# Both normalisations of a transformer kernel moved to ScalarE, and two pieces of the middle stage moved to the experts' stage

## The chip, the core and the metric

One NeuronCore of a Trainium2 chip: TensorE (PE) with its weight loads (PEld), VectorE (DVE), ScalarE (ACT), GpSimd (POOL) and SyncE (SP), which issues transfers. The metric is the time of one execution on the device in microseconds; the median of several runs is compared.

## What is computed

Two layers over x of 8 x 256 tokens of width 128, and a context of 8 x 256 tokens of width 96:

```
x = x + L0_cross_attention(norm(x), ctx)     # 16 heads of 64
x = x + L0_experts(norm(x))                  # 8 experts, 256 wide, top 2 of 8, gated
x = x + L1_cross_attention(norm(x), ctx)     # 16 heads of 8, with its own norms
x = x + L1_ffn(norm(x))                      # fake-quantised gate, up and down products
```

norm(x) is (x - mean) / sqrt(var + eps) over the 128 features. For the experts: the softmax of the gate logits gives 8 scores a token, the two highest are kept and divided by their sum + 1e-9, and the outputs of the experts are added with these weights; an expert is `(a * sigmoid(b)) @ Wo + bo`, with a, b the halves of `z @ W1 + b1`.

## The kernel before

Tokens are 16 tiles of 128 rows (t, or r in the experts' stage). Each engine has its own hand-written instruction order; semaphores join them. Products of 16-bit halves stand in for 32-bit ones: a value is copied into a high half by ScalarE, and VectorE writes the rest as the low half. The program is three blocks, and all engines meet at the end of each.

The **first block** is the first attention and isn't touched.

The **middle block** (line 836 on) runs 23 steps `i`. TensorE in step i turns the attention outputs of tile i (L844) and four rows of expert weights (L852, steps 3 to 10), projects tile i-1 (L860), turns the normalised tile i-3 (L871) and forms the gate logits of tile i-4 (L877 to L879); keys and values of the second attention are formed in steps 12 to 15 (L919, L927). ScalarE empties the banks: L938 twice a step, L958 for the weights' high half, L966 for the tile's, L975 for the logits, and the softmax's exponential for four tiles at a time (L944). VectorE: L1043 (weights' low half), L1060 (the normalisation of tile i-2, one instruction with mean and rstd as per-partition operands), L1065, L1068, L1070 (add the projection, moments), L1078 (low half), L1084 (a bias that L852 of the next step waits for), and the routes. GpSimd raises the variance to -1/2 (L1018). A *route* is what turns the scores of four tiles, a *group*, into weights: `route_part` with parts 0 to 10, part 0 in front of the exponential (L780, L782), parts 1 to 6 behind it (L787 to L825), parts 7 to 10 a multiple of a bias added to each of the four tiles (L830). Of the four groups (GATES = 4) the first three are routed wholly in this block and the last gets only part 0 there; its other ten parts stand in the experts' stage at the places of LATE_PARTS. SyncE waits for the keys' halves and issues 12 transfers (L1145) that place them, head by head, into a masked array k_mask.

The **last block** (line 1305 on) begins with the experts' stage: 16 tiles r of 8 experts e. TensorE makes three products an expert (L1316 to L1318) into one of four banks, and waits with expert e for the product of expert e-4 to be read. ScalarE takes the sigmoid (L1540, two buffers: e waits for the product of e-2), VectorE multiplies (L1711), GpSimd adds up the experts (L1966, L1969, L1973, L1978). One tile later TensorE turns the sum (L1338), ScalarE copies it (L1551), TensorE projects it (L1352), VectorE adds it to x and takes moments (L1741 to L1750), GpSimd L1984 gives rstd. Two tiles later VectorE normalises (L1731 at e = 5), TensorE turns (L1360), ScalarE copies (L1562), and for every second tile the queries are formed (L1345, L1556, L1736) and placed by SyncE (L1203). From tile 12 on the second attention's maxima (L1386, L1779) are woven in; the same block goes on with that attention and the last network.

Of the kernel before, what the change touches and what calls it, by code (L numbers as in the profile page):

```python
# [50 lines left out]
def cross_ffn_network(nc, x, ctx_tok, ctx_t, l0_wq_t, l0_wk_t, l0_wv, l0_wo, l0_bo, f0_wg, f0_w1, f0_b1,  # L51
                      f0_wo_t, f0_bo, l1_qw, l1_qb, l1_kw, l1_kb, l1_vw, l1_vb, l1_g, l1_b, l1_tg, l1_tb,
                      f1_cx, f1_cd, f1_wg, f1_wu, f1_wd, out):
    with ExitStack() as ctx:
# [716 lines left out]
        def route_part(dve, n, part):  # L771
            four = slice(4 * n, 4 * n + 4)
            p, r, e_sum, e_inv, c_sum = prob[:, four, :], rank[:, four, :], esum[:, four], einv[:, four], csum[:, four]
            at_start = 15 * n

# [60 lines left out]
        with nc.Block() as block:  # L836
            @block.tensor
            def _(pe):
                for i in range(LAST):
# [27 lines left out]
                    if 0 <= t < NT:  # L867
                        pe.wait_ge(z1_ready, t + 1)
# [62 lines left out]
            def _(act):  # L931
                for i in range(LAST):
                    t = i
                    if 2 <= t < NT:
                        act.wait_ge(o_t_done, t + 1)
                        wait(act, y1_done, t - 1)
                        for half, bank in enumerate((o_front, o_back)):
                            nc.scalar.activation(o_t[t % 2][half],  # L938
                                                 bank[:, :].rearrange("p (c q) -> p c q", c=4), ACT.Copy).then_inc(o_t_read, 1)
                    n = (i - ROUTE_AT - 1) // 4  # L940
# [23 lines left out]
                    if 0 <= t < NT:  # L964
                        act.wait_ge(z1t_done, t + 1)
                        nc.scalar.activation(zt_hi[:, P * t:P * t + P], z_bank[:, 0:P], ACT.Copy).then_inc(z1_hi_ready, 1)  # L966
# [70 lines left out]
            def _(dve):  # L1037
                nc.vector.memset(z1[:, :, D - 1:D], 1.0)
                for i in range(LAST):
# [16 lines left out]
                    t = i - LAG_Z  # L1056
                    if 0 <= t < NT:
                        dve.wait_ge(rs1, t + 1)
                        wait(dve, z1t_done, t - 1)
                        nc.vector.tensor_scalar(z1[:, t % 2, 0:D - 1], xres[:, t, 0:D - 1], mv[:, t, 0:1],  # L1060
                                                rstd[:, t:t + 1], ALU.subtract, ALU.mult).then_inc(z1_ready, 1)
# [14 lines left out]
                    if 0 <= t < NT:  # L1076
                        dve.wait_ge(z1_hi_ready, t + 1)
                        nc.vector.tensor_tensor(zt_lo[:, P * t:P * t + P], z_bank[:, 0:P], zt_hi[:, P * t:P * t + P],  # L1078
                                                ALU.subtract).then_inc(z1_lo_ready, 1)
# [47 lines left out]
                    if 0 <= n < GATES - 1 or n == GATES - 1 and stage == 0:  # L1127
# [7 lines left out]

            @block.sync
            def _(sp):
                sp.wait_ge(keys_filled, 2 * GT)
                sp.wait_ge(k_hi_ready, NT // 4)
                for a in range(3):  # L1140
                    if a == 2:
                        sp.wait_ge(k_lo_ready, NT // 4)
                    half = (k_hi, k_hi, k_lo)[a]
                    for j in range(4):
                        sp.dma_start(k_mask[ROWS * j + DH1 * a:ROWS * j + DH1 * a + DH1, j % 2, :, :],  # L1145
# [982 lines left out]
```

## Time and profile before

| | |
|---|---|
| three runs | 559.2, 560.2, 560.54 us (median 560.2) |
| the profiled execution | 558.7 us, of which the span is 557.0 |
| busy share of the span | PE 89%, VectorE 86%, ScalarE 72%, GpSimd 60% |
| TensorE's mean granted clock | 0.954 of full |
| middle block | 222.0 to 297.7 us of the span |
| experts' stage | 297.7 to 401.7 us |

Busy time is what an engine spends in instructions; waits are idle time in front of an instruction, put down to the one that ended last. A row of the timeline gives start and duration in us, the engine, the line of the kernel, the operation with its output and inputs, and in brackets the idle time in front and what ended it.

### The profile page before, as it was taken

What the parts mean: (1) busy time and instruction counts of PE and PEld (TensorE: products, weight loads), DVE (VectorE), ACT (ScalarE), POOL (GpSimd) and SP (SyncE); (2) the same over time, 40 slices, a digit from 0 to 9 for tenths busy, and PEclk for the clock granted to TensorE, in tenths of its full rate; (3) what the DMA queues carried; (4) which work ended last, traced back from release to release, by engine and by line L of the source; (5) the groups of instructions that cost most, each with busy time, mean ns of one, the idle gap of its engine ahead of it and who ended that gap; (6) DMA issues with size and microseconds to landing.
All of it is one profiled execution on the core that took longest, in us unless ns stands there. A gap on an engine that the chain in (4) does not pass through costs nothing. (4 is left out here: it accounts for less than half of the span.)

```text
span 557.0 us, 15382 instructions
## 1 busy us (share of the span) xinstructions
PE 496.7 (89%) x5609; PEld 320.4 (58%) x5610; DVE 481.1 (86%) x1158; ACT 398.8 (72%) x863; POOL 335.7 (60%) x407
## 2 busy tenths in 40 slices
PE   3998999999999997998886999999989999999523
PEld 1556888888888876988772455555423333334203
DVE  4798999999999997858976999998888999997687
ACT  4898999999999995456443555555548888887843
POOL 2696888888888888556742788788644111113111
PEclk9999999999999999999997999999959999999775
DMA  9100000000113110000015300000000000000002
GB/s 218 51 3 1 8 7 8 3 14 8 41 41 86 33 46 17 2 0 2 2 18 59 40 5 19 18 17 18 15 6 14 12 6 3 2 4 1 0 0 76
DMA packets 13839, 12.85 MB, mean 23 GB/s; under 512 B 5115, under 2 KB 11270, under 8 KB 13670
## 3 DMA queue, kind: packets, MB, share of 16 engines
q1 hardware_dynamic: 13766, 11.88, 9.3%
q8 instruction: 45, 0.74, 0.6%
q14 instruction: 28, 0.23, 0.1%
HBM read 7.55 MB, written 1.05 MB: 15 GB/s over the span
## 5 line engine op out<-in xcount | busy, mean ns | idle before, releaser
L517 POOL TENSOR_TENSOR p_lo<-p,p_hi 128x512 f16<-128x512 f32 x123 | 142.2, 1157 | 24.8 <-ACT p L419 21.0
L1586 ACT ACTIVATE arena_v<-wide 128x512 f32<-128x512 f32 x128 | 76.3, 599 | 16.2 <-PE wide L1406 14.0
L1779 DVE TENSOR_REDUCE neg_max<-wide 128x2 f32<-128x512 f32 x128 | 84.2, 684 | 2.9 <-PE wide L1386 1.4
L417 ACT ACTIVATE p_hi<-wide 128x512 f16<-128x512 f32 x128 | 76.5, 598 | 11.2 <-PE wide L350 7.6
L534 DVE TENSOR_REDUCE neg_max<-wide 128x4 f16<-128x1024 f32 x64 | 78.3, 1224 | 4.6 <-PE wide L328 0.3
L1540 ACT ACTIVATE arena_v<-wide 128x256 f32<-128x256 f32 x128 | 49.0, 384 | 44.8 <-PE wide L1318 25.3
L419 ACT ACTIVATE p<-wide 128x512 f32<-128x512 f32 x128 | 77.1, 602 | 0.0
L1711 DVE SCALAR_TENSOR_TENSOR arena_o<-arena_v,gate,wide 128x256 f32<-128x256 f32 x128 | 58.5, 477 | 11.5 <-ACT arena_v L1540 9.2
L369 PE MATMUL wide<-arena_v,p_hi 128*128 128x65 f16 x512 | 54.6, 195 | 3.3 <-POOL p_lo L517 3.3
L373 PE MATMUL wide<-arena_v,p_lo 128*128 128x65 f16 x512 | 54.5, 194 | 0.0
L371 PE MATMUL wide<-arena_v,p_hi 128*128 128x64 f16 x512 | 54.4, 193 | 0.0
L1316 PE MATMUL wide<-arena_v,zt_halves 128*128 128x512 f16 x128 | 49.2, 385 | 4.8 <-PEq L836 3.0
L1386 PE MATMUL wide<-arena_o,arena_v 64*128 64x256 f16 x256 | 52.5, 289 | 1.0 <-DVE neg_max L1779 1.0
L2022 POOL TENSOR_TENSOR xres<-xres,y_norm 128x64 f32<-128x64 f32 x32 | 10.3, 320 | 70.3 <-DVE y_norm L1790 70.3
L1406 PE MATMUL wide<-arena_v,arena_o 64*128 64x256 f16 x256 | 51.0, 282 | 0.1
L369 PEld LDWEIGHTS wide<-arena_v,p_hi 128*128 128x128 f16 x512 | 46.7, 97 | 5.3 <-issue 2.9
L1317 PE MATMUL wide<-arena_v,zt_halves 128*128 128x512 f16 x128 | 49.0, 383 | 0.0
L1318 PE MATMUL wide<-arena_v,zt_halves 128*128 128x512 f16 x128 | 49.0, 383 | 0.0
L546 DVE TENSOR_TENSOR qk_lo<-wide,qk_hi 128x512 f16<-128x512 f32 x64 | 44.0, 687 | 5.6 <-ACT qk_hi L425 5.6
L371 PEld LDWEIGHTS wide<-arena_v,p_hi 128*128 128x128 f16 x512 | 47.1, 98 | 0.7
L373 PEld LDWEIGHTS wide<-arena_v,p_lo 128*128 128x128 f16 x512 | 47.0, 97 | 0.0
L1420 PE MATMUL wide<-arena_v,v_stage 128*32 128x256 f32 x512 | 41.3, 395 | 0.2 <-ACT arena_v L1586 0.2
(317 smaller groups left out, 1375.2 us busy)
## 6 DMA issues: line engine op xcount, KB each, us to landing
shift_rows<-neg_max_t SPq DMA_DIRECT2D x128, 0.5 KB
arena_v<-in_f_w SPq DMA_DIRECT2D x8, 256.0 KB, 2.9
arena_o<-ctx_halves SPq DMA_DIRECT2D x12, 128.0 KB
arena_v<-arena_o SPq DMA_DIRECT2D x96, 16.0 KB
out<-xres SPq DMA_DIRECT2D x4, 256.0 KB, 2.2
arena_o<-in_ctx_t SPq DMA_DIRECT2D x1, 768.0 KB, 5.8
xres<-in_x SPq DMA_DIRECT2D x1, 768.0 KB, 10.2
arena_v<-in_ctx_tok SPq DMA_DIRECT2D x4, 192.0 KB, 2.6
```

The lines of the kernel that those rows point to most:

```text
L369: nc.tensor.matmul(dst, p_hi[:, ring, at:at + P], v_hi[:, tile, h, :], start=(k == 0), stop=False)
L371: nc.tensor.matmul(dst[:, 0:DH0], p_hi[:, ring, at:at + P], v_lo[:, tile, h, :], start=False, stop=False)
L373: last = nc.tensor.matmul(dst, p_lo[:, ring, at:at + P], v_hi[:, tile, h, :], start=False, stop=(k == QT - 1))
L417: nc.scalar.activation(p_hi[:, s % RING, cols], score_bank[s % 2][:, cols], ACT.Exp, scale=SCALE0)
L419: nc.scalar.activation(p32[:, s % 2, cols], score_bank[s % 2][:, cols], ACT.Exp, scale=SCALE0).then_inc(p32_ready, 1)
L517: nc.gpsimd.tensor_tensor(p_lo[:, s % RING, cols], p32[:, s % 2, cols], p_hi[:, s % RING, cols], ALU.subtract).then_inc(lo_ready, 1)
L534: nc.vector.tensor_reduce(neg_max[:, g, 0:8].rearrange("p (r j q) -> p r j q", r=2, j=2)[:, :, pp, :], max_bank[:, :].rearrange("p (r q k) ...
L1386: last = nc.tensor.matmul(max_home(s)[:, S * q:S * q + S], q_mix[rows, g, at + P * q:at + P * q + P], k_mask[rows, s % 2, g, at:at + S], s ...
L1406: last = nc.tensor.matmul(score_bank[s % 2][:, S * k:S * k + S], k_mask[rows, s % 2, g, at + P * k:at + P * k + P], q_mix[rows, g, at:at + ...
L1586: nc.scalar.activation(p1[:, s % RING1, :], score_bank[s % 2][:, :], ACT.Exp, scale=SCALE1).then_inc(p1_ready, 1)
L1711: nc.vector.scalar_tensor_tensor(glu[:, e, :], sig[:, e % 2, :], gate[:, bass.ds(k * 2 + r, 1), e:e + 1].rearrange("p a b -> p (a b)"), h_ ...
L1779: nc.vector.tensor_reduce(neg_max1[:, g, QT * j:QT * j + QT], max_home(s)[:, :].rearrange("p (q k) -> p q k", q=QT), AX.X, ALU.max, negate ...
```

## The change

Both normalisations of full tiles move from VectorE to ScalarE and become two instructions: mean - x (Identity with a pointer bias and scale -1), then times rstd (Copy with a pointer scale). The sign is turned back where the turned tile is copied out (scale -1), the constant column is -1 instead of 1, and the low half uses a fused multiply and subtract. In the second case the last two tiles stay on VectorE, with a memset of the column in front. The third group's parts 1 to 6 run on VectorE ahead of the experts' first tile, its parts 7 to 10 behind the third expert of the first tile; the last group's part 1 comes one expert later. The keys' twelve transfers are issued by SyncE at the start of the last block. The turned second-normalised tiles go into the banks' old weight buffers (o_t) instead of the keys' place, as the keys are now read later, so that ScalarE's wait for k_placed goes.

```diff
@@ -772,6 +772,10 @@
             at_start = 15 * n
+            if n == GATES - 2 and part > 0:
+                at_start += 1
+            if n == GATES - 1 and part == 0:
+                at_start = 15 * (GATES - 2) + 1
@@ -865,7 +869,7 @@
                     if 0 <= t < NT:
-                        pe.wait_ge(z1_ready, t + 1)
+                        pe.wait_ge(z1_ready, 2 * t + 2)
                         pe.wait_ge(wg_shifted, 3)
@@ -937,6 +941,16 @@
                                                  bank[:, :].rearrange("p (c q) -> p c q", c=4), ACT.Copy).then_inc(o_t_read, 1)
+                    t = i - LAG_Z
+                    if 0 <= t < NT:
+                        act.wait_ge(mv1, t + 1)
+                        wait(act, z1t_done, t - 1)
+                        nc.scalar.activation(z1[:, t % 2, 0:D - 1], xres[:, t, 0:D - 1], ACT.Identity, bias=mv[:, t, 0:1],
+                                             scale=-1.0).then_inc(z1_ready, 1)
+                        act.wait_ge(z1_ready, 2 * t + 1)
+                        act.wait_ge(rs1, t + 1)
+                        nc.scalar.activation(z1[:, t % 2, 0:D - 1], z1[:, t % 2, 0:D - 1], ACT.Copy,
+                                             scale=rstd[:, t:t + 1]).then_inc(z1_ready, 1)
                     n = (i - ROUTE_AT - 1) // 4
@@ -963,7 +977,8 @@
                         act.wait_ge(z1t_done, t + 1)
-                        nc.scalar.activation(zt_hi[:, P * t:P * t + P], z_bank[:, 0:P], ACT.Copy).then_inc(z1_hi_ready, 1)
+                        nc.scalar.activation(zt_hi[:, P * t:P * t + P], z_bank[:, 0:P], ACT.Copy,
+                                             scale=-1.0).then_inc(z1_hi_ready, 1)
                     if i == 1:
@@ -1035,7 +1050,7 @@
             def _(dve):
-                nc.vector.memset(z1[:, :, D - 1:D], 1.0)
+                nc.vector.memset(z1[:, :, D - 1:D], -1.0)
                 for i in range(LAST):
@@ -1053,12 +1068,6 @@
                         nc.vector.tensor_copy(slot_fill[:, :, :], slot_ones[:, :].unsqueeze(2).to_broadcast([P, 2, 2]))                            .then_inc(rows_ones, 1)
-                    t = i - LAG_Z
-                    if 0 <= t < NT:
-                        dve.wait_ge(rs1, t + 1)
-                        wait(dve, z1t_done, t - 1)
-                        nc.vector.tensor_scalar(z1[:, t % 2, 0:D - 1], xres[:, t, 0:D - 1], mv[:, t, 0:1],
-                                                rstd[:, t:t + 1], ALU.subtract, ALU.mult).then_inc(z1_ready, 1)
                     t = i - LAG_PROJECT
@@ -1075,8 +1084,9 @@
                         dve.wait_ge(z1_hi_ready, t + 1)
-                        nc.vector.tensor_tensor(zt_lo[:, P * t:P * t + P], z_bank[:, 0:P], zt_hi[:, P * t:P * t + P],
-                                                ALU.subtract).then_inc(z1_lo_ready, 1)
+                        nc.vector.scalar_tensor_tensor(zt_lo[:, P * t:P * t + P], z_bank[:, 0:P], -1.0,
+                                                       zt_hi[:, P * t:P * t + P], ALU.mult,
+                                                       ALU.subtract).then_inc(z1_lo_ready, 1)
                     n = i - W1_AT + 1
@@ -1124,7 +1134,7 @@
-                    if 0 <= n < GATES - 1 or n == GATES - 1 and stage == 0:
+                    if 0 <= n < GATES - 2 or GATES - 2 <= n < GATES and stage == 0:
                         for part in ROUTE_PARTS[stage]:
@@ -1132,18 +1142,6 @@
                                                 k_hi[:, 512 * n:512 * n + 512], ALU.subtract).then_inc(k_lo_ready, 1)
-
-            @block.sync
-            def _(sp):
-                sp.wait_ge(keys_filled, 2 * GT)
-                sp.wait_ge(k_hi_ready, NT // 4)
-                for a in range(3):
-                    if a == 2:
-                        sp.wait_ge(k_lo_ready, NT // 4)
-                    half = (k_hi, k_hi, k_lo)[a]
-                    for j in range(4):
-                        sp.dma_start(k_mask[ROWS * j + DH1 * a:ROWS * j + DH1 * a + DH1, j % 2, :, :],
-                                     half[ROWS * j:ROWS * j + ROWS, :]).then_inc(k_placed, 16)
@@ -1160,7 +1158,11 @@
         rstd_x2 = sb1("rstd_x2", [P, 2])
-        z2_t = ctx_halves[:, :].bitcast(F32)
+        z2_t = [half for two in o_t for half in two]
+
+        def z2_turned(columns, at):
+
+            return z2_t[at // 4].rearrange("p c q -> p (c q)")[:, P * (at % 4):P * (at % 4) + columns]
@@ -1342,7 +1344,7 @@
                     pe.wait_ge(z2t_read, 2 * n + 2)
-                    nc.tensor.matmul(q_bank[:, 0:S], q_arr[:, :], z2_t[:, S * n:S * n + S], start=True,
+                    nc.tensor.matmul(q_bank[:, 0:S], q_arr[:, :], z2_turned(S, QT * n), start=True,
                                      stop=True).then_inc(q_done, 1)
@@ -1354,7 +1356,10 @@
                 def second_back(t):
-                    pe.wait_ge(z2_ready, t + 1)
+                    if t < NT - 2:
+                        pe.wait_ge(z2_ready, 2 * t + 2)
+                    else:
+                        pe.wait_ge(last_mixed, 3 + t - NT + 3)
                     wait(pe, q_lo_ready, t // 2)
@@ -1541,6 +1546,8 @@
                             mixes_out(r - 1)
+                        if has(k, r - LAG_Z2) and e == AT_NORMAL:
+                            normal(r - LAG_Z2)
                         if queries_at(k, r) and e == AT_QUERIES:
@@ -1551,15 +1558,25 @@
+                def normal(t):
+                    p = t % 2
+                    act.wait_ge(spread_2, 2 * t + 2)
+                    wait(act, z2t_done, t - 1)
+                    nc.scalar.activation(z2[:, p, 0:D - 1], xres[:, t, 0:D - 1], ACT.Identity, bias=mv_x2[:, p, 0:1],
+                                         scale=-1.0).then_inc(z2_ready, 1)
+                    act.wait_ge(z2_ready, 2 * t + 1)
+                    act.wait_ge(rs2, t + 1)
+                    nc.scalar.activation(z2[:, p, 0:D - 1], z2[:, p, 0:D - 1], ACT.Copy,
+                                         scale=rstd_x2[:, p:p + 1]).then_inc(z2_ready, 1)
+
                 def query_high(n):
...
                 def second_out(t):
-                    if t == 0:
-                        act.wait_ge(k_placed, 192)
                     act.wait_ge(z2t_done, t + 1)
-                    nc.scalar.activation(z2_t[:, P * t:P * t + P], q_bank[:, S:S + P], ACT.Copy).then_inc(z2t_read, 1)
+                    nc.scalar.activation(z2_turned(P, t), q_bank[:, S:S + P], ACT.Copy,
+                                         scale=-1.0 if t < NT - 2 else 1.0).then_inc(z2t_read, 1)
@@ -1671,8 +1688,8 @@
-                LATE_PARTS = [(0, 5), (1, 3), (2, 4), (4, 4), (5, 3), (6, 4), (7, 4), (8, 4), (9, 4), (10, 4)]
-                nc.vector.memset(z2[:, :, D - 1:D], 1.0)
+                LATE_PARTS = [(0, 6), (1, 3), (2, 4), (4, 4), (5, 3), (6, 4), (7, 4), (8, 4), (9, 4), (10, 4)]
+                nc.vector.memset(z2[:, :, D - 1:D], -1.0)
@@ -1712,29 +1729,31 @@
                                                            ALU.mult).then_inc(glu_ready, 1)
+                            if (r, e) == (0, 2):
+                                for part in range(7, 11):
+                                    route_part(dve, GATES - 2, part)
                             if (r, e) in LATE_PARTS:
...
                                 step(0, r - NT + 4 - LEAD_MAX)
-                        if has(k, r - LAG_Z2) and e == AT_NORMAL:
-                            normal(r - LAG_Z2)
                         if queries_at(k, r) and e == AT_QUERIES:
...
-                def normal(t):
-                    p = t % 2
-                    dve.wait_ge(rs2, t + 1)
-                    wait(dve, z2t_done, t - 1)
-                    nc.vector.tensor_scalar(z2[:, p, 0:D - 1], xres[:, t, 0:D - 1], mv_x2[:, p, 0:1], rstd_x2[:, p:p + 1],
-                                            ALU.subtract, ALU.mult).then_inc(z2_ready, 1)
-
                 def query_low(n):
...
                                             ALU.subtract).then_inc(q_lo_ready, 1)
+
+                def normal(t):
+                    p = t % 2
+                    dve.wait_ge(rs2, t + 1)
+                    dve.wait_ge(z2t_done, t - 1)
+                    nc.vector.memset(z2[:, p, D - 1:D], 1.0)
+                    nc.vector.tensor_scalar(z2[:, p, 0:D - 1], xres[:, t, 0:D - 1], mv_x2[:, p, 0:1], rstd_x2[:, p:p + 1],
+                                            ALU.subtract, ALU.mult).then_inc(last_mixed, 1)
@@ -1745,6 +1764,7 @@
                     dve.wait_ge(spread_2, 2 * t + 1)
+                    wait(dve, z2_ready, 2 * t - 2)
                     nc.vector.bn_aggr(mv_x2[:, p, :], stats2[:, p, :]).then_inc(spread_2, 1)
@@ -1836,6 +1856,8 @@
                         nc.vector.reciprocal(clip_sig[:, :], clip_sig[:, :]).then_inc(clip_ready, 1)
+                for part in range(1, 7):
+                    route_part(dve, GATES - 2, part)
                 for r in range(NT):
@@ -2044,6 +2066,12 @@
             def _(sp):
+                sp.wait_ge(keys_filled, 2 * GT)
+                for a in range(3):
+                    half = (k_hi, k_hi, k_lo)[a]
+                    for j in range(4):
+                        sp.dma_start(k_mask[ROWS * j + DH1 * a:ROWS * j + DH1 * a + DH1, j % 2, :, :],
+                                     half[ROWS * j:ROWS * j + ROWS, :]).then_inc(k_placed, 16)
                 sp.wait_ge(slots_filled, GT)
...
                     for n in range(12):
```

## Rows read from the trace of the kernel before

**Rows 1.** us; busy us of PE, PEld, DVE, ACT, POOL in three stretches; TensorE clock
```profile
222.00:297.70 75.70, 62.95 (x529) 57.54 (x529) 60.35 (x233) 34.88 (x91) 41.30 (x62) 0.95 0.06 8
297.70:401.70 104.00, 101.93 (x511) 53.24 (x511) 90.61 (x247) 58.52 (x164) 80.37 (x91) 0.99 0.13 22
...
290.00:297.70 7.70, 0.95 (x11) 0.74 (x11) 6.25 (x28) 1.10 (x6) 0.79 (x2) 0.74 0.53 61
```

**Rows 2.** waits, 220 to 298 and then 297.7 to 405: total us, times, longest
```profile
DVE arena_v L1043 <- ACT arena_v L958: 7.4, 5, 2.6
...
PE wide L871 <- DVE zt_halves L1078: 4.4, 4, 1.4
...
PEld wide L1316 <- DVE arena_o L1711: 6.4, 12, 1.3
```

**Rows 3.** timeline, end of the middle block: start, us, engine, line
```profile
288.34 8.53 SPq L1145 DMA_DIRECT2D arena_o<-ctx_halves  x12
...
290.10 0.18 DVE L1070 BATCH_NORM_AGGREGATE mv<-stats 128x2 f32<-128x6 f32 x1
...
290.37 0.18 DVE L787 TENSOR_REDUCE arena_v<-arena_v 128x4 f32<-128x32 f32 x1
...
290.67 0.57 POOL L1018 TENSOR_TENSOR rstd<-var_eps,minus_half 128x1 f32<-128x1 f32 x1
...
291.70 0.34 DVE L1060 TENSOR_SCALAR z<-xres,mv,rstd 128x127 f32<-128x127 f32 x1
...
294.18 0.28 DVE L1078 TENSOR_TENSOR zt_halves<-wide,zt_halves 128x128 f16<-128x128 f32 x1
...
295.17 1.16 DVE L830 SCALAR_TENSOR_TENSOR xres<-fbo_bc,arena_v,xres 128x128 f32<-128x128 f32 x4
...
296.69 0.23 ACT L944 ACTIVATE arena_v<-arena_v 128x32 f32<-128x32 f32 x1 [1.72 <-DVE arena_v L782]
...
297.75 0.59 PE L1316 MATMUL wide<-arena_v,zt_halves 128*128 128x512 f16 x1 [2.99 <-PEq L836]
```

**Rows 4.** groups of ScalarE's instructions by form, 222 to 557: busy us, mean ns
```profile
L966 ACT ACTIVATE zt_halves<-wide 128x128 f16<-128x128 f32 x16 | 4.4, 277 | 15.3 <-PE wide L871 15.3
...
L1642 ACT ACTIVATE zt_halves<-arena_v 128x512 bf16<-128x512 f32 x3 | 1.8, 624 | 0.5 <-DVE arena_v L1869 0.4
...
L1638 ACT ACTIVATE arena_v<-arena_v,x_inv 128x512 f32<-128x512 f32 x2 | 1.3, 714 | 0.9 <-DVE x_inv L1854 0.9
L1540 ACT ACT_TABLE_LOAD x1 | 1.3, 1283 | 0.8 <-PEq L836 0.8
```

**Rows 5.** line 1060: ns least, median, most
```profile
L1060 DVE TENSOR_SCALAR z<-xres,mv,rstd x16: 326/336/1033, 227.8 to 291.7; 128x127 f32<-128x127 f32 x16
```

**Rows 6.** timeline, step 6 of the middle block
```profile
243.45 0.62 ACT L958 ACTIVATE arena_v<-wide 128x512 f16<-128x512 f32 x1
...
244.10 0.69 DVE L1043 SCALAR_TENSOR_TENSOR arena_v<-wide,arena_v 128x512 f16<-128x512 f32 x1 [2.62 <-ACT arena_v L958]
```

**Rows 7.** timeline, the experts' first tiles
```profile
299.64 0.48 DVE L1711 SCALAR_TENSOR_TENSOR arena_o<-arena_v,gate,wide 128x256 f32<-128x256 f32 x1 [1.80 <-ACT arena_v L1540]
...
304.24 1.27 POOL L1969 TENSOR_TENSOR arena_o<-arena_o 128x512 f32<-128x512 f32 x1
...
304.43 1.12 DVE L791 TENSOR_TENSOR arena_v<-arena_v 128x32 f32<-128x32 f32 x1
...
320.46 0.39 PE L1316 MATMUL wide<-arena_v,zt_halves 128*128 128x512 f16 x1 [0.77 <-DVE arena_o L1711]
```

**Rows 8.** timeline, tile 4 of the experts' stage
```profile
330.42 0.38 ACT L1540 ACTIVATE arena_v<-wide 128x256 f32<-128x256 f32 x1 [0.82 <-DVE arena_o L1711]
...
330.50 0.87 DVE L1711 SCALAR_TENSOR_TENSOR arena_o<-arena_v,gate,wide 128x256 f32<-128x256 f32 x2
```

**Rows 9.** timeline, the experts' last tile
```profile
400.72 0.39 ACT L1540 ACTIVATE arena_v<-wide 128x256 f32<-128x256 f32 x1 [0.26 <-PE wide L1318]
...
401.14 0.48 DVE L1711 SCALAR_TENSOR_TENSOR arena_o<-arena_v,gate,wide 128x256 f32<-128x256 f32 x1 [0.17 <-ACT arena_v L1540]
```

## Prediction

> **What bounds the kernel now.** I read the profile in the order in which the change meets it: the two stages it edits, who waits for whom in each, and then the places where one stage hands over to the next. The change touches only the middle stage (projection, first normalisation, gate; 222.0 to 297.7) and the experts' stage (297.7 to about 401.7). In the middle stage TensorE is busy for 63 of 75.7 us and VectorE for 60; in the experts' stage TensorE is busy for 101.9 of 104 and ScalarE for only 58.5 [rows 1]. So VectorE and TensorE share the bound, and ScalarE has room on average. In the last 7.7 us of the middle stage TensorE has 0.95 us of work: there a chain sets the end.
>
> The waits say which engine is late for which. TensorE waits for VectorE's low halves (L1078) 4.4 us; VectorE waits 7.4 us for ScalarE's copies at L958, five times [rows 2]. So ScalarE, with half of its time free, is late at five places of the middle stage, and more work ahead of L958 is not free there. In the experts' stage TensorE's weight loads wait twelve times, 6.4 us, for VectorE's products (L1711).
>
> **The stage's end.** The last tile is added and has its moments at 290.10, GpSimd has its rstd at 291.24, but VectorE takes L1060 only at 291.70, behind the third group's parts 1 and 2, and L1078 of that tile only at 294.18, behind parts 3 to 5. Then come part 6 and the four L830, the last group's maximum (L780, 296.25), and ScalarE's exponential at 296.69, over at 296.92. SyncE issues the twelve key transfers from 288.34 to 296.87, so it ends in the same moment. The next stage starts 0.8 us later [rows 3]. Either edit alone, routes or keys, would leave the other one to hold the stage; the change moves both.
>
> **Part 1, the end of the middle stage: -2.35 us.** With the route parts gone, I lay out the chain again from the same rows: moments 290.28, rstd 291.24, ScalarE's second step 291.30 to 291.65. TensorE can't turn the tile before the low half of the tile before it (L1078) is out; ScalarE's high half of that tile now queues behind the second step, until about 291.9, so that low half ends near 292.2 and the last turn starts at 292.4, no sooner than in the trace. The gain is after it: high half 292.7, low half 293.05 instead of 294.18, and the gate products, logits, L780 and L782 follow as they did after 294.18 and the routes, giving the exponential at 294.34 instead of 296.69. That is 2.35. If ScalarE's two steps come 0.7 late it is 1.6; if nothing queues it is 2.7.
>
> **Part 2, the first normalisation on ScalarE: +0.35 us.** A copy of 128 columns takes 277 ns (L966). The same shape with a per-partition operand isn't in the trace; L1638 (pointer scale, 512 columns) takes 714 where L1642 (none) takes 624, so one step is 277 + 90 = 367 ns. The second waits for the first and overlaps with what follows by some 0.1, so ScalarE's queue grows by about 0.7 us a tile [rows 4]. VectorE loses L1060, median 336 ns, and its next instruction comes 0.25 us sooner [rows 5]. Bounds of the ScalarE price: 0.5 (two 277s that overlap) and 1.0.
> Now the eight steps with a W1 unit, step by step. At step 6 ScalarE reaches L958 at 243.45 straight behind its other copies, VectorE waits 2.62 us for it [rows 6] and comes to L1084 at 245.88, just when TensorE is ready for L852 at 246.10. The ScalarE steps sit ahead of L958 there: +0.70 - 0.25 = +0.45 on the path. Step 3 is the same with a wait of 0.66: +0.62 by VectorE's own order; step 4: no wait for ScalarE, -0.25; steps 5 and 7: nothing, because TensorE's own 4 us of work hides it; step 8: +0.27. That is +1.1 by step 8. In steps 9 to 11 VectorE is busy without a break and TensorE waits for it, so three removed L1060 give back 0.75. From step 12 to 15 TensorE works without a break and VectorE's relief is hidden. Sum +0.35. Both ends: full price at the five waits, 5 x 0.45 - 0.75 = +1.5; and nothing lost, with 0.75 and one blocked L1060 (1,033 ns against 336 [rows 5]) gained, -1.4.
> The changed L1078 (one more constant) and the minus signs cost nothing: same operands, same shapes, hidden in the same queue slots.
>
> **Part 3, routes of the third group in the experts' stage: +2.0 us.** At the stage's start VectorE has nothing to do for 1.9 us: ScalarE loads its table (1.28 us) and the first product is at 299.64 [rows 4, 7]. Parts 1 to 6 now stand there. In the middle stage, without neighbours, they ran from 290.37 to 295.17 [rows 3]; less 0.45 in which L1060 stood among them, 4.35 us. So the first product is at +4.5 instead of +1.94 us from the stage's start. Products then run back to back, 0.49 each, which wins back the 1.55 us that VectorE had waited until the sixth; the four L830 (1.1 us, after the third product) and the last group's part 1, now one expert later, follow. The first product of the second tile lands at +10.75 instead of +8.75: 2.0 us late. From 303.6 to 323.9 VectorE has no idle time at all, and TensorE's wait at 320.46 is for it [rows 7], so nothing absorbs the delay. Bounds: 1.2 if GpSimd doesn't block part 1, 2.5 if TensorE's clock, at 1.2 GHz at the stage's start (the first L1316 took 0.59 us, a later one 0.39 [rows 3, 7]), comes back later than it did.
> Who blocks whom matters here: L791 takes 0.19 us alone and 1.12 next to GpSimd's L1969 [rows 7]. The Trainium skill, "SBUF — State Buffer" (Who interferes with whom), says why: a VectorE instruction with two SBUF inputs and a GpSimd instruction that reads SBUF exclude each other for their whole length. By that rule, moving routes next to GpSimd's mixes is dear, and parts 1 to 6 go free only because GpSimd's first mix waits for the fourth product; the trace agrees.
> Keys: twelve issues of 0.66 to 0.73 us move from the end of one stage to the start of the next, where SyncE waits for queries for tens of us and the keys are first read at tile 12. Nothing is queued behind them that is due before tile 4. Cost 0; if they were late, they would show before L1386.
>
> **Part 4, the second normalisation: -0.25 us.** In every second tile up to the tenth a VectorE chain makes TensorE wait one tile later. Taking L1731 (0.25) out of it moves L1711 of the seventh expert, but the eighth needs its sigmoid (330.42 to 330.80), which needs the sixth's product, so it can start at 330.84 instead of 330.89 [rows 8]. Five tiles x 0.05 = 0.25. If the whole 0.25 came through it would be 1.25. On ScalarE the 0.7 us stand between the sixth and seventh sigmoid, which has that slack.
>
> **Part 5, the end of the experts' stage: +0.35 us.** In the last tile there is no slack: sigmoid 400.08, sigmoid 400.72, product 401.14 [rows 9]. Two steps of 0.37 after the mix copy put the sigmoids at 400.55 and 400.85 and the last product at 401.40: +0.26. The memset in front of the last-but-one tile's normalisation, on the path now, is +0.09. The last two tiles stay on VectorE. Bounds 0 and 0.8.
>
> **Sum**, against the profiled execution (558.7 us, span 557.0): -2.35 + 0.35 + 2.0 - 0.25 + 0.35 = +0.1, so 558.8. It lies 1.5 us under the median of the three runs; carried over to that median, 560.3.
>
> **The rivals.**
> A, the relief of VectorE is worth more (faster): the second normalisation's whole 0.25 comes through in five tiles (-1.0 more) and part 1 of the last group isn't blocked (-0.8), or the W1 steps lose nothing (-0.35). Sum -2.0, 558.2 us. For it: TensorE's twelve waits for VectorE in the experts' stage [rows 2]. Against it: the sigmoid that waits for the product before it.
> B, ScalarE becomes late in the W1 steps (slower): each of the five waits of rows 2 grows by 0.45 and step 3's by more, nothing damped, +1.5 instead of +0.35, and the high halves queue behind the second step at the stage's end (0.75 of the gain lost). Sum +2.0, 562.2 us. It decides when a ScalarE normalisation costs over 0.9 us. Rows 2 speak for it; TensorE's own 4 us a step speak against it. The Trainium skill, "ScalarE: Activation LUTs" (Rules for kernel authors), has adds and multiplies on VectorE rather than ScalarE; by that rule this is the outcome. The trace agrees on the price (367 ns twice against 336 once) and shows where ScalarE has room.
> C, the change doesn't do what it says: a new function on ScalarE brings table loads, 1.28 us each [rows 4], at each alternation. Thirty would be +38, 598 us. Copies stand among exponentials and sigmoids now without one, which speaks against it.
>
> **How the numbers follow.** No measurable change 0.45, A 0.32, B 0.20, C 0.02, else 0.01. About 0.3% (1.7 us) is what a measurement of this kernel can tell from none. Predicted 560.3 us. The even case has its own range 558.6 to 561.8; with A and B the bounds of the five parts give 557.4 to 562.4. Faster 0.32, same 0.45, slower 0.23.
>
> **What would show it.** The middle stage ends some 2 us sooner after its start; its exponential follows L782 directly. The first L1711 is 4.5 us after the first L1316, and VectorE is without a break until tile 3. VectorE's wait for L958 grows from 7.4. The prediction is wrong if the second tile's first product is under 1.2 us late, if table loads are over four, or if the stage at L1386 and after changes.

## The result, and the profile after

The changed kernel takes 557.45 us in the median of six runs (556.75 to 559.6) where the kernel before takes 560.59 (559.2 to 561.17): a ratio of 0.9963, 95% interval [0.9948, 0.9978], 1.2 to 2.9 us faster. A second comparison gave 557.25 against 560.31 us, 0.9945 [0.9933, 0.9958]. The forecast was no measurable change at 560.3 us. The gain is small, and both intervals exclude "no change". The two medians of the first comparison are 3.1 us apart, which is more than its interval says, and the record doesn't show why; so the size of the gain is known only as 1.2 to 3.8 us. One execution each of 595, 708 and 940 us, in the comparisons of the experiments below, was in a slow state and is left out.

The profiled execution of the changed kernel is its slowest, 559.6 us with a span of 557.9; the one of before had been among its fastest. The two spans differ by +0.9 us, against the medians. So the two profiles can't be subtracted as a whole. What can be compared are pieces between fixed marks. First the two stages, with the columns of [rows 1]; here the middle stage begins at 222.06 and ends at 296.08 us.

```profile
222.06:296.08 74.02, 64.32 (x529) 58.77 (x530) 49.84 (x197) 45.25 (x124) 41.05 (x62) 0.94 0.01 1
296.08:400.60 104.52, 101.88 (x504) 52.48 (x505) 90.52 (x250) 65.18 (x190) 79.43 (x90) 0.98 0.17 27
```

VectorE is 10.5 us less busy in the middle stage and ScalarE 10.4 us more, for a stage that is 1.7 us shorter; the experts' stage is 0.5 us longer. ScalarE's prices, answering to [rows 4] (line, tile, form and count; busy us, mean ns of one; idle in front):

```profile
L952 ACT ACTIVATE z<-z,rstd 128x127 f32<-128x127 f32 x16 | 6.4, 401 | 2.6 <-POOL rstd L1033 2.1
L948 ACT ACTIVATE z<-xres,mv 128x127 f32<-128x127 f32 x16 | 6.4, 401 | 2.6 <-DVE mv L1079 2.6
...
L980 ACT ACTIVATE zt_halves<-wide 128x128 f16<-128x128 f32 x16 | 4.4, 274 | 5.9 <-PE wide L875 5.7
...
L1545 ACT ACT_TABLE_LOAD x1 | 1.3, 1283 | 0.3 <-PEq L840 0.3
```

A step takes 401 ns where 367 were estimated: 127 ns more than the copy of a turned tile, not 90. That copy reads another kind of operand (a bank) and writes 16 bits, so the share of the pointer alone isn't isolated. Table loads behind 222 us are three, as before. The end of the middle stage, answering to [rows 3]:

```profile
291.19 0.18 DVE L1079 BATCH_NORM_AGGREGATE mv<-stats 128x2 f32<-128x6 f32 x1
...
292.43 0.40 ACT L952 ACTIVATE z<-z,rstd 128x127 f32<-128x127 f32 x1 [0.62 <-POOL rstd L1033]
...
293.47 0.45 PE L875 MATMUL wide<-ident,z 128*128 128x128 f32 x1 [1.41 <-DVE zt_halves L1087]
...
294.26 0.29 DVE L1087 SCALAR_TENSOR_TENSOR zt_halves<-wide,zt_halves 128x128 f16<-128x128 f32 x1 [0.94 <-ACT zt_halves L980]
...
295.55 0.23 ACT L958 ACTIVATE arena_v<-arena_v 128x32 f32<-128x32 f32 x1 [0.48 <-DVE arena_v L786]
296.03 6.42 SPq L2073 DMA_DIRECT2D arena_o<-ctx_halves  x9
296.05 1.28 ACT L1545 ACT_TABLE_LOAD   x1 [0.27 <-PEq L840]
...
296.08 0.59 PE L1318 MATMUL wide<-arena_v,zt_halves 128*128 128x512 f16 x1 [1.23 <-PEq L840]
```

From the last moments to the exponential it is now 4.36 us (291.19 to 295.55) instead of 6.59 (290.10 to 296.69), and from there to the experts' first product 0.53 instead of 1.06. The experts' first tile, answering to [rows 7]:

```profile
300.42 0.19 DVE L829 TENSOR_TENSOR gate<-arena_v 128x32 f32<-128x32 f32 x1
300.53 1.47 DVE L1728 SCALAR_TENSOR_TENSOR arena_o<-arena_v,gate,wide 128x256 f32<-128x256 f32 x3
301.91 1.14 DVE L834 SCALAR_TENSOR_TENSOR xres<-fbo_bc,arena_v,xres 128x128 f32<-128x128 f32 x4
302.96 1.86 DVE L1728 SCALAR_TENSOR_TENSOR arena_o<-arena_v,gate,wide 128x256 f32<-128x256 f32 x4
...
304.15 0.38 PE L1318 MATMUL wide<-arena_v,zt_halves 128*128 128x512 f16 x1
...
305.16 1.02 DVE L795 TENSOR_TENSOR arena_v<-arena_v 128x32 f32<-128x32 f32 x1
```

The first L1728 comes 4.45 us after the stage's first product (4.5 forecast). TensorE reaches the second tile after 8.07 us (296.08 to 304.15), against 6.54 in the profile before.

### The profile page after: what moved, and what is told of

Its sections match the earlier page's. It is cut to its first block and busy times, and to the rows that moved or that the text cites. A ratio compares the mean times of both kernels' runs of the same rounds, so it can differ in the third digit from the quotient of the medians.

```text
span 557.9 us, 15457 instructions
## 1 busy us (share of the span) xinstructions
PE 500.3 (90%) x5610; PEld 321.3 (58%) x5610; DVE 471.4 (84%) x1130; ACT 416.8 (75%) x923; POOL 335.9 (60%) x407
## 5 line engine op out<-in xcount | busy, mean ns | idle before, releaser
L1728 DVE SCALAR_TENSOR_TENSOR arena_o<-arena_v,gate,wide 128x256 f32<-128x256 f32 x128 | 57.6, 477 | 12.2 <-ACT arena_v L1545 8.4
## 6 DMA issues: line engine op xcount, KB each, us to landing
xres<-in_x SPq DMA_DIRECT2D x1, 768.0 KB, 10.4
```

The lines of the kernel that those rows point to most:

```text
L1728: nc.vector.scalar_tensor_tensor(glu[:, e, :], sig[:, e % 2, :], gate[:, bass.ds(k * 2 + r, 1), e:e + 1].rearrange("p a b -> p (a b)"), h_ ...
```

## The experiments

Each profile is cut at the same marks: the additions of the projection to x of tiles 1 and 15 in the middle stage (L1065 before), the experts' first product, their second and last tile, the second attention's first exponential. All pieces are in us. "Full clock back" is how long after the experts' first product the granted clock rose from 0.50 to 1.00. What lies ahead of tile 1 isn't in the pieces: that addition comes at 228.07 to 230.06 us in the six profiles of the kernel before (mean 228.85), and at 229.86 and 229.27 in the two of the changed kernel.

| kernel | ratio to before, 95% | tile 1 to 15 | to the experts | full clock back | first tile | tiles 1 to 15 | last tile to exponential | rest |
|---|---|---|---|---|---|---|---|---|
| before, profile 1 | | 60.69 | 8.31 | 2.75 | 6.54 | 90.31 | 19.76 | 142.59 |
| before, mean of 6 | | 60.74 | 8.31 | 3.71 | 7.00 | 90.34 | 19.71 | 142.62 |
| changed | 0.9963 [0.9948, 0.9978] | 60.68 | 5.54 | 3.62 | 8.07 | 90.48 | 19.82 | 143.38 |
| changed, again | 0.9945 [0.9933, 0.9958] | 60.77 | 5.38 | 3.58 | 8.06 | 90.49 | 18.94 | 142.57 |
| norms_only | 0.9996 [0.9987, 1.0005] | 60.66 | 8.33 | 5.98 | 8.12 | 90.16 | 19.91 | 143.08 |
| moves_only | 0.9973 [0.9963, 0.9984] | 60.81 | 4.98 | 3.73 | 8.07 | 90.58 | 19.74 | 143.42 |
| first_norm_only | 0.9999 [0.9987, 1.001] | 60.75 | 8.33 | 2.68 | 6.47 | 90.32 | 19.87 | 142.45 |
| second_norm_only | 1.0001 [0.9991, 1.0012] | 60.70 | 8.34 | 3.76 | 7.01 | 90.29 | 19.83 | 142.53 |
| routes_stay | 0.9988 [0.9975, 1.0] | 60.66 | 7.74 | 4.59 | 7.43 | 90.21 | 19.54 | 142.92 |
| keys_stay | 1.0025 [1.0013, 1.0037] | 60.68 | 8.31 | 4.35 | 8.06 | 90.48 | 19.82 | 142.47 |
| before_filled | 0.9974 [0.9961, 0.9988] | 60.71 | 8.32 | never fell | 5.18 | 90.31 | 20.17 | 142.77 |
| after_filled | 0.9975 [0.9965, 0.9986] | 60.65 | 5.83 | (below) | 8.89 | 90.09 | 20.33 | 142.66 |
| after_filled_twice | 0.9924 [0.991, 0.9937] | 60.68 | 5.83 | (below) | 8.94 | 90.07 | 18.63 | 141.00 |
| after_filled_tail | 0.9921 [0.9906, 0.9937] | 60.66 | 5.38 | 3.49 | 8.07 | 90.43 | 18.64 | 141.00 |

**The change in halves.** norms_only has both normalisations on ScalarE and leaves routes and keys where they were; moves_only is the reverse.

```diff
# norms_only, against the changed kernel
-            if n == GATES - 2 and part > 0:
-                at_start += 1
...
-                    if 0 <= n < GATES - 2 or GATES - 2 <= n < GATES and stage == 0:
+                    if 0 <= n < GATES - 1 or n == GATES - 1 and stage == 0:
```

> Both normalisations on ScalarE, routes and keys left where they were. The prediction's walk gives +0.35 (weight steps), -0.25 (tiles 2 to 10) and +0.35 (last tile): +0.5 us against before. The rival, relief of VectorE that comes through, gives -1.0 to -2.0 us. A third, that the gain comes from TensorE's clock being granted for longer, gives a mean clock in the runs that is higher than before's wherever the time is lower.

> Routes of the third group and the keys' transfers in the experts' stage, both normalisations on VectorE as before. The prediction's parts 1 and 3 give -2.4 + 2.0: -0.4 us. If the move carries the measured gain of the whole change it gives -3 us; the middle block then ends 2 to 3 us sooner and the experts' stage loses under 1.

The normalisations alone change nothing that can be measured; the moves alone give a gain whose interval overlaps that of the first comparison (1.5 us of ratio against 2.1), but not that of the second (3.1). The third idea of the expectation, a clock granted for longer, doesn't explain the gain of moves_only: its mean granted clock is 0.953 over nine runs, as in the kernel before (0.953 over 33). It may have a part in the rest of the changed kernel's gain, where the mean clock is 0.956 over five runs against 0.953 over nine in the second comparison. The pieces say how: moves_only takes 3.33 us off the stretch ahead of the experts and gives 1.07 back in the first tile and 0.24 in the others, against the mean of six.

**One normalisation at a time.** In each, the other normalisation, the routes and the keys are as before.

```diff
# first_norm_only, against the kernel before
-                        pe.wait_ge(z1_ready, t + 1)
+                        pe.wait_ge(z1_ready, 2 * t + 2)
...
+                        nc.scalar.activation(z1[:, t % 2, 0:D - 1], xres[:, t, 0:D - 1], ACT.Identity, bias=mv[:, t, 0:1],
+                                             scale=-1.0).then_inc(z1_ready, 1)
...
-                        nc.vector.tensor_scalar(z1[:, t % 2, 0:D - 1], xres[:, t, 0:D - 1], mv[:, t, 0:1],
-                                                rstd[:, t:t + 1], ALU.subtract, ALU.mult).then_inc(z1_ready, 1)
```

> Only the first normalisation on ScalarE. Prediction: +0.35 us. Relief of VectorE: -0.75 or better. ScalarE late at the weight steps: +1.5.

> Only the second normalisation on ScalarE, the last two tiles on VectorE. Prediction: -0.25 + 0.35 = +0.1 us. Relief that comes through in five tiles: -0.9 us.

Both are level with the kernel before. Inside the middle stage the first one is not level all the way. These are the additions to x of tiles 1, 7, 11 and 15 in the timeline of the kernel before, and then in first_norm_only:

```profile
228.75 0.29 DVE L1065 TENSOR_TENSOR xres<-wide,xres 128x128 f32<-128x128 f32 x1
...
253.38 0.28 DVE L1065 TENSOR_TENSOR xres<-wide,xres 128x128 f32<-128x128 f32 x1
...
272.95 0.28 DVE L1065 TENSOR_TENSOR xres<-wide,xres 128x128 f32<-128x128 f32 x1
...
289.44 0.29 DVE L1065 TENSOR_TENSOR xres<-wide,xres 128x128 f32<-128x128 f32 x1 [0.21 <-PE wide L860]
```

```profile
228.35 0.29 DVE L1070 TENSOR_TENSOR xres<-wide,xres 128x128 f32<-128x128 f32 x1 [0.91 <-PE wide L860]
...
253.70 0.28 DVE L1070 TENSOR_TENSOR xres<-wide,xres 128x128 f32<-128x128 f32 x1
...
270.97 0.28 DVE L1070 TENSOR_TENSOR xres<-wide,xres 128x128 f32<-128x128 f32 x1
...
289.09 0.29 DVE L1070 TENSOR_TENSOR xres<-wide,xres 128x128 f32<-128x128 f32 x1 [0.46 <-PE wide L860]
```

Counted from tile 1, tile 7 is 0.72 us late (25.35 against 24.63), tile 11 is 1.58 us early (42.62 against 44.20), and tile 15 is where it was (60.74 against 60.69). Between them tiles 8, 9 and 10 are 0.46 and 0.22 us late and 0.03 early. So the steps with expert weights lose 0.72, and the next three, in which VectorE is the late one, give back 0.25 each, 0.75 in all: the account is level at tile 10. The lead of tile 11 is gone by tile 13, as TensorE works without a break there (kernel before, columns of [rows 1]):

```profile
274.00:289.40 15.40, 15.40 (x130) 13.82 (x128) 12.29 (x42) 8.19 (x20) 9.23 (x14) 1.00 0.01 2
```

**One of the two moves left out.**

```diff
# keys_stay, against the changed kernel: the middle block has its SyncE part again
+            @block.sync
+            def _(sp):
+                sp.wait_ge(keys_filled, 2 * GT)
...
+                        sp.dma_start(k_mask[ROWS * j + DH1 * a:ROWS * j + DH1 * a + DH1, j % 2, :, :],
# routes_stay, against the changed kernel
-                for part in range(1, 7):
-                    route_part(dve, GATES - 2, part)
```

> The changed kernel with the third group's routes back in the middle block (keys' transfers stay late). If both pieces held the end of the middle block, the block ends where it did before (8.3 us behind the last tile's addition) and the time is that of norms_only, 0 to -0.3 us against before. If the keys alone held it, it ends 2.8 us sooner.

> The changed kernel with the keys' transfers back in the middle block (routes stay late). If both pieces held the end, the block ends with SyncE's twelfth issue, 8 us behind the last tile's addition, the routes' cost at the experts' start remains, and the time is 0 to +2 us against before. If the routes alone held it, it is as fast as the change, -2 us.

keys_stay is slower than the kernel before. SyncE holds the block's end alone, and the moved routes are paid for nothing. Its timeline:

```profile
289.33 8.54 SPq L1155 DMA_DIRECT2D arena_o<-ctx_halves  x12
...
295.44 0.23 ACT L958 ACTIVATE arena_v<-arena_v 128x32 f32<-128x32 f32 x1 [0.48 <-DVE arena_v L786]
...
298.75 0.58 PE L1330 MATMUL wide<-arena_v,zt_halves 128*128 128x512 f16 x1 [4.00 <-PEq L840]
```

The exponential is as early as in the changed kernel, but the next block's first product starts 0.88 us after SyncE's last issue (297.87). In the kernel before this distance is the same (296.87 to 297.75, [rows 3]), so there SyncE had been the last, by 0.5 us: the exponential ends at 296.92, and 0.30 us behind it, the distance seen in the changed kernel, would be 297.22. routes_stay shows the same from the other side: without the keys in the way its stretch shrinks by 0.57 us (8.31 to 7.74), and the product follows the exponential at 0.54 us, as in the changed kernel.

**What sets the first tile.** Of the ten profiles without the moved routes (without filling), the first tile's length goes with the return of the full clock, for instance 2.68 and 6.47, 2.75 and 6.54, 3.60 and 6.93, 3.96 and 7.12, 4.31 and 7.30, 4.59 and 7.43, 5.98 and 8.12 us; each us later costs half a us. With them (five profiles) it is 8.06 or 8.07 at every return from 3.49 to 4.35; no later return was seen with them. The windows show why (columns of [rows 1]; the clock is the third number from the end); the kernel before, then norms_only:

```profile
297.75:300.50 2.75, 2.75 (x7) 0.98 (x8) 0.54 (x2) 1.63 (x2) 0.00 (x0) 0.50 0.53 61
300.50:304.29 3.79, 3.79 (x19) 1.67 (x18) 2.57 (x7) 2.30 (x6) 1.32 (x2) 1.00 0.48 54
```

```profile
297.12:303.10 5.98, 5.98 (x15) 2.07 (x16) 1.75 (x5) 2.78 (x5) 0.00 (x0) 0.50 0.49 56
303.10:305.24 2.14, 2.14 (x12) 0.96 (x11) 1.36 (x5) 1.15 (x3) 1.32 (x2) 1.00 0.58 61
```

TensorE is busy for every us of the first tile in both: it is the bound, at 1.2 GHz for the first part and 2.4 GHz behind it, after a stage's end with 0.95 us of work in 7.7 [rows 1]. To test this, before_filled and after_filled add TensorE products whose results nobody reads to the end of the middle stage.

```diff
# before_filled, against the kernel before; after_filled has 4, 5 and 5
+                    filler = {17: 4, 18: 5, 19: 10}.get(i, 0)
+                    if i == 17:
+                        pe.wait_ge(o_t_read, 2 * NT)
+                    for _ in range(filler):
+                        nc.tensor.matmul(o_front[:, :], zt_hi[:, 0:P], zt_hi[:, 0:512], start=True, stop=True)
```

> Before, with 19 extra products on TensorE (their result is read by nobody) in the gap at the end of the middle block. Theory of the clock: what VectorE's late start costs depends on how long TensorE still runs at 1.2 GHz behind the gap. With the gap filled the clock stays at 2.4 GHz, the experts' first tile takes under 6.2 us instead of 6.5 to 8.1, and the time is 0.5 to 2 us under before. Rival, that VectorE and ScalarE's table load set the first tile: no change.

> The change, with 14 extra products on TensorE in the same gap. Theory of the clock: the first tile stays at 8.0 us, as VectorE sets it, so filling wins nothing over the change (-2 to -3 us against before) and the change is worth only 0.7 us between the two filled kernels. Rival, that the clock also holds the changed kernel's first tile: 1 us or more faster than the change.

before_filled keeps the full clock across the gap, its first tile takes 5.18 us, and it is 0.26% faster than the kernel before. after_filled is no faster than before_filled (558.55 and 558.51 us), so between two filled kernels nothing is left of the change's gain: 5.18 us against 8.89 in the first tile is 3.7 us, more than the 2.5 won ahead of it. (The tile takes 8.89 and not 8.07; the clock, held over the gap, fell later, inside the tile:)

```profile
295.01:301.20 6.19, 3.97 (x18) 1.67 (x19) 5.63 (x22) 2.86 (x6) 0.00 (x0) 1.00 0.42 58
301.20:304.60 3.40, 3.40 (x10) 1.16 (x8) 3.21 (x10) 1.34 (x4) 2.08 (x2) 0.50 0.55 58
```

**The profiles again, and what was still open.** The kernel before was profiled five more times, the changed kernel once more and timed.

> The kernel before, profiled again. If the experts' first tile of the kernel before depends on when TensorE's full clock comes back (it lasted 6.54 us with the clock back 2.75 us after the stage's first product), it comes between 6.5 and 8.1 us here, later return, longer tile; stretch from tile 15's first product to the experts' first 8.3 us. If the 6.54 us is a property of the kernel, as the prediction took it, it comes at 6.5 again.

> As the run ahead of it, once more: by the first theory the first tile's length follows the clock's return (about 7.0 us at a return after 3.8 us, 8.1 us after 6.0 us); by the second it is 6.5 us again.

> The kernel before, profiled a fourth time, to see one of its slower executions in pieces. Theory: its pieces that VectorE's order sets don't move (8.3 us ahead of the experts' stage, 90.3 us for tiles 1 to 15); the first tile takes 6.5 to 8.1 us with the clock's return, and any time above 559 us lies in it and in the half-clock stretches of the other gaps. Rival: a slower execution is slower all over, and the pieces above are longer too.

> As the run ahead of it: the fixed pieces 8.3 and 90.3 us again, the first tile between 6.5 and 8.1 us.

> As the two runs ahead of it. Over all profiles of the kernel before the mean first tile should be about 7.2 us, so that the moved routes cost 0.9 us on average where 2.0 us were predicted.

> The changed kernel again. Theory: the first tile lasts 8.0 to 8.1 us wherever the clock comes back, as VectorE sets it; the stretch ahead of the experts' stage lasts 5.5 us; the ratio to the kernel before is 0.996 (0.995 to 0.998). Rival (the first difference was chance among the clock's stretches): the ratio's interval holds 1.

The first tile came out at 6.93, 7.12, 7.30, 7.04 and 7.06 us. The profile on which the prediction rests, at 6.54, is the shortest of six; the mean is 7.00. The slowest execution (560.88 us) has the same fixed pieces as the others, 8.30 and 90.36 us; it isn't slower all over. The stretch from the last tile to the program's end is 162.3 us in all six (162.27 to 162.37), and 163.2 and 161.5 in the two of the changed kernel.

**A faster version.** after_filled_twice adds products to both gaps, the second one being the drained tail of the experts' stage; after_filled_tail to the second alone:

```diff
# after_filled_tail, against the changed kernel (10 products in the tail, and 1 in each of six early maxima)
+                def filler(n):
+                    for _ in range(n):
+                        nc.tensor.matmul(h_bank[0][:, :], zt_hi[:, 0:P], zt_hi[:, 0:512], start=True, stop=True)
...
+                    pe.wait_ge(glu_ready, NT * E)
+                    filler(3)
                     mixes_back(NT - 1)
```

> The changed kernel with products whose results nobody reads at the end of the middle block and in the drained tail of the experts' stage. Theory: both gaps end with TensorE at full clock, which is worth 1 us at the second (the first product after the tail follows at the full clock), so 0.994 of the kernel before. Rival: the extra products delay the waiting ones behind them by as much as the clock gives, and the ratio stays at 0.9965 to 0.9975, as in the run with products at the first gap alone.

> The changed kernel with the products whose results nobody reads in the tail of the experts' stage alone, none at the end of the middle block. Theory: the filled first gap gave nothing to the changed kernel (first tile 8.9 us instead of 8.06), the filled tail gave all: first tile 8.06 us again, the tail 18.6 us, the rest of the program 141.0 us, ratio 0.991. Rival: the first filling helped too, and without it the ratio is 0.994 or above.

Both are faster than either kernel: 555.75 and 555.29 us against 560.31 and 559.94 for the kernel before, and 557.25 for the changed kernel in the first of the two comparisons. The first gap's filling adds nothing, the tail's gives all. The tail in the changed kernel (its first profile), and then in after_filled_tail:

```profile
394.63:414.45 19.82, 16.37 (x74) 7.05 (x71) 15.81 (x42) 8.04 (x23) 12.61 (x27) 0.78 0.05 14
414.45:420.00 5.55, 5.47 (x39) 1.70 (x38) 4.22 (x8) 3.88 (x9) 0.00 (x0) 0.50 0.04 11
```

```profile
393.71:412.35 18.64, 17.47 (x90) 7.62 (x87) 15.81 (x42) 8.03 (x23) 12.56 (x27) 1.00 0.05 14
412.35:420.00 7.65, 7.41 (x82) 2.94 (x81) 7.22 (x13) 7.06 (x16) 2.63 (x6) 1.00 0.05 14
```

With 16 more products the clock doesn't fall in the tail, which is 1.2 us shorter than in this profile of the changed kernel and 0.3 shorter than in the other, and the attention behind it starts at full clock: its 82 products in 7.65 us compare with 39 in 5.55. That is worth 2.4 us in the rest against this profile and 1.6 against the other.

## Why the prediction was wrong

**Part 1, the stage's end (-2.35 forecast): -2.77, and -2.93 in the second profile.** The chain was right: 4.36 instead of 6.59 us is -2.23. What was missed is another 0.53 in the handover. The prediction read that SyncE and the exponential end in the same moment and took the rest as given; but a block's end comes 0.88 us after SyncE's last issue and 0.30 us after ScalarE's last end (295.78 to 296.08), so SyncE alone held it. routes_stay bears that out: with SyncE out of the way the stretch is 0.57 us shorter, and the product follows the exponential at once. That either edit alone would leave the other to hold the stage was right: 0 and 0.57 us for one, 2.8 for both.

**Part 2, the first normalisation (+0.35): nothing up to tile 15.** The loss in the weight steps and the gain behind them are both there, and VectorE's wait for ScalarE's copy (L958, now L972) grew from 7.4 us [rows 2] as foreseen; the row of the changed kernel's waits:

```profile
DVE arena_v L1058 <- ACT arena_v L972: 9.9, 5, 3.3
```

The term that was mis-sized is the loss in the weight steps: +0.72 us at tile 7, where +1.1 was laid out. The three removed L1060 gave back 0.75, as forecast, so nothing was left at tile 10; which of the weight steps lost less than laid out stays open. What came after was hidden by TensorE, as the prediction said. ScalarE's steps do cost 0.4 to 0.6 us at the stage's end (5.38 and 5.54 us with them, 4.98 in moves_only), which part 1 had in its sum.

**Part 3, the routes (+2.0): the step that failed most.** VectorE's side came as laid out: first product at 4.45 us, 4.5 forecast; L795 blocked for 1.02. The first tile is 8.07 us. But what it replaces isn't a fixed 6.54: without the routes, that tile waits for TensorE's clock, and takes 6.5 to 8.1 us. The prediction took one draw for the kernel's own length. The move costs 1.07 on average there (1.5 against the one profile), and 0.14 in the tiles behind it (0.24 in moves_only). VectorE's first product of the second tile, which the prediction put at 10.75 instead of 8.75 us, comes at 10.41 instead of 8.70, or instead of 9.17 in the mean of six: 1.2 us late, just at the limit under which the prediction called itself wrong. The bound was put on the wrong side, too: the prediction gave 2.5 us if the clock came back later, yet up to 4.35 us a later clock lengthened only the first tile without the moved routes, and made the move cheaper. If the tile with them still took 8.07 us at 5.98, where the tile without them took 8.12, the move would cost nothing there; that was not run. VectorE's new work stands under TensorE's slow one.

**Part 4, the second normalisation (-0.25):** -0.05 in second_norm_only, too small to measure, as the reason given (the sigmoid that needs the product before it) says. **Part 5, the tail (+0.35):** about +0.15. The last product starts 6.69 us into the last tile (401.32, the second of this pair) instead of 6.55 [rows 9], in both profiles of the changed kernel and in norms_only, but not in moves_only. The whole piece scatters by more: +0.11 in the first profile, -0.77 in the second.

```profile
400.93 0.87 DVE L1728 SCALAR_TENSOR_TENSOR arena_o<-arena_v,gate,wide 128x256 f32<-128x256 f32 x2 [0.70 <-ACT arena_v L1545]
```

**Sum.** Against the mean of six profiles, with the changed kernel's first: -0.06 - 2.77 + 1.07 + 0.14 + 0.11 = -1.5 us, where +0.1 was forecast. Of the difference 0.9 us is in part 3 and 0.4 each in parts 1 and 2. The same sum against the one profile before is -1.0. The sum lies in the first interval (-2.9 to -1.2) and outside the second (-3.8 to -2.4), so it is not the whole gain: 0.6 us of the first ratio and 1.6 of the second aren't in it. It leaves out the rest of the program, which the change doesn't touch and which was 0.76 us longer in this profile; in the second profile the five terms give -2.5 and the rest -0.05. What differs between the two is mostly where the slow clock falls in the later gaps: the stretch from the last tile to the end, 162.3 us before, is 163.2 in one and 161.5 in the other, and 159.6 where the filled tail kept the clock. Why that should come out shorter on average for the changed kernel isn't shown.

**The rivals.** A, at 558.2 us, had the right direction by the wrong mechanism, so its nearness is luck: the second normalisation's relief did not come through, and part 1 of the last group was blocked for 1 us all the same. B would have shown in first_norm_only, which is level; ScalarE is late at L958 and the lateness is absorbed. Beside B stood the Trainium skill, "ScalarE: Activation LUTs" (Rules for kernel authors), with adds and multiplies on VectorE. The trace agrees on the price, which was an estimate in the prediction (367 ns) and is now measured: 401 ns twice against 336 once; the time is set elsewhere. C was nothing: the three table loads are where they were.

## What to carry to other kernels

Before work is moved behind a gap, ask which engine bounds the first microseconds there; if it is TensorE at half its clock, part of another engine's work is hidden there (here VectorE started 2.55 us later and the tile took 1.07 longer on average), and the price read from one profile is one draw of a scattering number. At a meeting of all engines find the last one by its own distance to what follows, not by equal end times, and see what comes next behind it: here the keys moved alone gave 0.6 us at the stage's end, the routes alone nothing, both 2.8. Where a gap remains, a few TensorE products without a reader can be worth more than such a change; in the changed kernel they were worth nothing at the first gap, where VectorE is the bound behind it.

## What the runs showed of the hardware

- The next block's first product starts 0.88 us after SyncE's last issue (two kernels; 0.90 in norms_only), and 0.30 us after ScalarE's last instruction.
- The granted clock comes back to 1.00 between 2.68 and 5.98 us after the first product behind much the same gap; in the two profiles whose windows are shown TensorE is busy in all of that time.
- Filling a gap can move the slow stretch instead of removing it: in after_filled it came at 301.20, for 3.40 us, after 6.19 us in which TensorE was busy for 3.97.
- A ScalarE step with an operand by pointer took 401 ns at 127 columns, where the copy of 128 columns out of a bank into 16 bits took 274; at 512 columns the difference was 90 [rows 4].
